# Head-group fold of a cross-attention kernel: loops written out, four weight slots, other PSUM banks and load order

## The diff under test

The loops over pairs of groups are written out on every engine, with constants for g. The query/key/value weights use the four slots of the buffer that the expert weights use later (`RS = 4`), and the expert loads follow in the same ring. The value products go to `bankS` instead of the second half of `bankP`, and keys have semaphores of their own (`k_ps`, `kt_ok`), so query products wait for the keys' split alone. Group 0's query weights are the second load of the queue; ScalarE splits their high part in two halves, VectorE writes the first low half, GpSimd the second. On TensorE the query products of group 0 now come before the keys and values of group 1. The statistics of x are spread over groups 2 to 5, two tiles each.

```diff
--- before.py
+++ after.py
@@ -203,14 +203,15 @@
         hid_ps = bankR[:, 0, :]
 
         ctx_ld, x_ld, const_ld = sem("ctx_ld"), sem("x_ld"), sem("const_ld")
-        kvq_ld = [sem(f"kvq_ld{i}") for i in range(2)]
+        kvq_ld = [sem(f"kvq_ld{i}") for i in range(RS)]
         kv1_ld = sem("kv1_ld")
         wo_ld = [sem(f"wo_ld{i}") for i in range(2)]
         ffn_ld = [sem(f"ffn_ld{i}") for i in range(RS)]
         prep = sem("prep")
         onerow_ok, tg_ok, made_ok = sem("onerow_ok"), sem("tg_ok"), sem("made_ok")
         gwhi_ok, gwlo_ok = sem("gwhi_ok"), sem("gwlo_ok")
-        kv_ps, k_hi, kv_sb = sem("kv_ps"), sem("k_hi"), sem("kv_sb")
+        k_ps, kv_ps, k_hi, kt_ok, kv_sb = sem("k_ps"), sem("kv_ps"), sem("k_hi"), sem("kt_ok"), sem("kv_sb")
+        wq0_hi, wq0_lo = sem("wq0_hi"), sem("wq0_lo")
         wq_hi, wq_lo = sem("wq_hi"), sem("wq_lo")
         a_ps, a_hi, a_lo = sem("a_ps"), sem("a_hi"), sem("a_lo")
         vo_ps, vo_hi, vo_lo = sem("vo_ps"), sem("vo_hi"), sem("vo_lo")
@@ -259,22 +260,28 @@
 
         @block.sync
         def _(sp):
-            def load_kvq(g, s):
-
-                sp.wait_ge(kv_ps, g - 1)
-                sp.wait_ge(wq_lo, g - 1)
-                sp.dma_start(raw_kvq[:, s, :], kvq[bass.ds(g, 1), :, :].rearrange("g p n -> p (g n)")).then_inc(kvq_ld[s], 16)
-
-            def load_wo(g, s):
-
-                sp.wait_ge(vo_ps, (g - 1) * 2)
-                sp.dma_start(raw_wo[:, s, :], wo[bass.ds(g, 1), :, :].rearrange("g p n -> p (g n)")).then_inc(wo_ld[s], 16)
+            def load_kvq(g):
+
+                if g >= RS:
+                    sp.wait_ge(kv_ps, g - RS + 1)
+                    sp.wait_ge(wq_lo, g - RS + 1)
+                if g == RS:
+                    sp.wait_ge(wq0_lo, 1)
+                sp.dma_start(raw_kvq[:, g % RS, :], kvq[g]).then_inc(kvq_ld[g % RS], 16)
+
+            def load_wo(g):
+
+                wait(sp, vo_ps, (g - 1) * 2)
+                sp.dma_start(raw_wo[:, g % 2, :], wo[g]).then_inc(wo_ld[g % 2], 16)
 
             def load_ffn(m):
 
                 if m >= RS:
                     sp.wait_ge(wf_lo, m - RS + 1)
-                s = (m + 2) % RS
+                else:
+                    sp.wait_ge(kv_ps, NG - RS + m + 1)
+                    sp.wait_ge(wq_lo, NG - RS + m + 1)
+                s = m % RS
                 sp.dma_start(raw[:, s, :], ffn[m]).then_inc(ffn_ld[s], 16)
 
             def store_x2(n):
@@ -282,32 +289,32 @@
                 sp.dma_start(x2d[cols(n), :], xn2[:, n % 2, :]).then_inc(x2_st[n % 2], 16)
 
             sp.dma_start(ctx_kv0[:, :], ctxT_kv0).then_inc(ctx_ld, 16)
+            sp.dma_start(raw_kvq[:, 0, 2 * HD:], kvq[0, :, 2 * HD:]).then_inc(kvq_ld[0], 16)
+            load_wo(0)
             sp.dma_start(raw_kvq[:, 1, 0:2 * HD], kvq[1, :, 0:2 * HD]).then_inc(kv1_ld, 16)
-            sp.dma_start(raw_kvq[:, 0, 2 * HD:], kvq[0, :, 2 * HD:]).then_inc(kvq_ld[0], 16)
             sp.dma_start(raw_kvq[:, 1, 2 * HD:], kvq[1, :, 2 * HD:]).then_inc(kvq_ld[1], 16)
-            sp.dma_start(raw_wo[:, 0, :], wo[0]).then_inc(wo_ld[0], 16)
             sp.dma_start(raw_wo[:, 1, :], wo[1]).then_inc(wo_ld[1], 16)
+            load_kvq(2)
             sp.dma_start(mask_u8[:, :], mask).then_inc(const_ld, 16)
             sp.dma_start(gates_sb[:, :], gates).then_inc(const_ld, 16)
             sp.dma_start(ident[:, :], ident_c).then_inc(const_ld, 16)
             sp.dma_start(before[:, :], before_c).then_inc(const_ld, 16)
             sp.dma_start(gw_sb[:, :], gwT).then_inc(const_ld, 16)
-            load_kvq(2, 0)
+            load_kvq(3)
             sp.dma_start(x_sb[:, :].rearrange("p (t d) -> p t d", d=D), x.rearrange("(t p) d -> p t d", p=P)).then_inc(x_ld, 16)
-            load_wo(2, 0)
-            load_kvq(3, 1)
-            load_wo(3, 1)
-            with sp.Fori(2, NG // 2) as it:
-                for s in range(2):
-                    load_kvq(it * 2 + s, s)
-                    load_wo(it * 2 + s, s)
-
-            load_ffn(0)
-            load_ffn(1)
-            sp.wait_ge(wq_lo, NG)
-            sp.wait_ge(kv_ps, NG)
-            for m in range(2, 6):
-                load_ffn(m)
+            load_kvq(4)
+            load_wo(2)
+            load_kvq(5)
+            load_wo(3)
+            load_kvq(6)
+            load_wo(4)
+            load_kvq(7)
+            for g in range(5, NG):
+                load_wo(g)
+                load_ffn(g - 5)
+            load_ffn(3)
+            load_ffn(4)
+            load_ffn(5)
             load_ffn(6)
             load_ffn(7)
             store_x2(0)
@@ -326,26 +333,31 @@
 
         @block.tensor
         def _(pe):
-            def keys_values(g, s, n):
-
-                if isinstance(g, int) and g == 0:
+            def keys_values(g):
+
+                s = g % 2
+                if g == 0:
                     pe.wait_ge(ctx_ld, 16)
                     w = ctx_kv0[:, NB * S:]
                 else:
-                    if isinstance(g, int) and g == 1:
+                    if g == 1:
                         pe.wait_ge(kv1_ld, 16)
                     else:
-                        pe.wait_ge(kvq_ld[s], (n + 1) * 16)
-                    w = raw_kvq[:, s, 0:2 * HD]
+                        pe.wait_ge(kvq_ld[g % RS], (g // RS + 1) * 16)
+                    w = raw_kvq[:, g % RS, 0:2 * HD]
                 wait(pe, kv_sb, g - 1)
-                pe.matmul(bankP[:, s, 0:NB * S], w[:, 0:HD], ctx_sb[:, :], start=True, stop=True)
-                pe.matmul(bankP[:, s, NB * S:], w[:, HD:], ctx_sb[:, :], start=True, stop=True).then_inc(kv_ps, 1)
-
-            def query_side(g, s):
-
-                pe.wait_ge(kv_sb, g + 1)
-                pe.wait_ge(wq_lo, g + 1)
+                pe.matmul(bankP[:, s, 0:NB * S], w[:, 0:HD], ctx_sb[:, :], start=True, stop=True).then_inc(k_ps, 1)
+                pe.matmul(bankS[:, s, 0:NB * S], w[:, HD:], ctx_sb[:, :], start=True, stop=True).then_inc(kv_ps, 1)
+
+            def query_side(g):
+
+                s = g % 2
+                pe.wait_ge(kt_ok, g + 1)
+                if g > 0:
+                    pe.wait_ge(wq_lo, g + 1)
                 for hh in range(2):
+                    if g == 0:
+                        pe.wait_ge(*((wq0_lo, 1) if hh == 0 else (wq_lo, 1)))
                     wait(pe, a_lo, (g - 1) * 2 + hh + 1)
                     for k in range(KD):
                         c = hh * D + k * P
@@ -353,9 +365,11 @@
                                     KT_hi[:, s, :], KT_lo[:, s, :], True, True)
                     mm.then_inc(a_ps, 1)
 
-            def output_side(g, s, n):
-
-                pe.wait_ge(wo_ld[s], (n + 1) * 16)
+            def output_side(g):
+
+                s = g % 2
+                pe.wait_ge(wo_ld[s], (g // 2 + 1) * 16)
+                pe.wait_ge(kv_sb, g + 1)
                 for pair in range(2):
                     wait(pe, vo_lo, (g - 1) * 2 + pair + 1)
                     for r in range(2):
@@ -364,15 +378,6 @@
                             mm = pe.matmul(bankR[hh * S:(hh + 1) * S, pair, r * D:(r + 1) * D], VT[:, s, b * S:(b + 1) * S],
                                            raw_wo[:, s, hh * D:(hh + 1) * D], start=True, stop=True)
                     mm.then_inc(vo_ps, 1)
-
-            def heads(it):
-                g = it * 2
-                keys_values(g + 1, 1, it)
-                query_side(g, 0)
-                output_side(g, 0, it)
-                keys_values(g + 2, 0, it + 1)
-                query_side(g + 1, 1)
-                output_side(g + 1, 1, it)
 
             def turn_x(b):
 
@@ -572,20 +577,19 @@
                 mm.then_inc(y_ps, 1)
 
 
-            keys_values(0, 0, 0)
-            heads(0)
-            with pe.Fori(1, NG // 2 - 1) as it:
-                heads(it)
+            keys_values(0)
+            query_side(0)
+            keys_values(1)
+            output_side(0)
+            for g in range(1, NG - 1):
+                keys_values(g + 1)
+                query_side(g)
+                output_side(g)
             pe.wait_ge(const_ld, 80)
-            it = NG // 2 - 1
-            keys_values(NG - 1, 1, it)
-            query_side(NG - 2, 0)
-            output_side(NG - 2, 0, it)
-            query_side(NG - 1, 1)
+            query_side(NG - 1)
             turn_x(0)
-            output_side(NG - 1, 1, it)
-
-            pe.wait_ge(onerow_ok, 1)
+            output_side(NG - 1)
+
             pe.wait_ge(bias_ok, 1)
             pe.wait_ge(kv_sb, NG)
             pe.wait_ge(a_lo, 2 * NG)
@@ -681,14 +685,20 @@
 
         @block.scalar
         def _(act):
-            def split_wq(g, s, n):
-                act.wait_ge(kvq_ld[s], (n + 1) * 16)
+            def split_wq(g):
+                act.wait_ge(kvq_ld[g % RS], (g // RS + 1) * 16)
                 wait(act, a_ps, (g - 1) * 2)
-                act.copy(w_hi[:, s, 0:2 * D], raw_kvq[:, s, 2 * HD:KVQ]).then_inc(wq_hi, 1)
-
-            def split_k(g, s):
```

(107 more changed lines are left out.)

## The computation

```python
x = x + tanh(g_xattn[0]) * xattn(layernorm(x), ctx, mask, Wq, Wk, Wv, Wo)
x = x + tanh(g_ffn[0]) * moe(layernorm(x), gate_w, w1, w3, w2, sw1, sw3, sw2)

def xattn(text, vision, mask, Wq, Wk, Wv, Wo):      # 16 query heads, 8 key/value heads of 128
    q = (text @ Wq).reshape(4, 256, 16, 128).transpose(0, 2, 1, 3)
    k, v = [(vision @ W).reshape(4, 64, 8, 128).transpose(0, 2, 1, 3) for W in (Wk, Wv)]
    k, v = repeat(k, 2, axis=1), repeat(v, 2, axis=1)
    attn = softmax(where(mask, einsum('bhtd,bhsd->bhts', q, k) / sqrt(128), -inf))
    return einsum('bhts,bhsd->bhtd', attn, v).transpose(0, 2, 1, 3).reshape(4, 256, 2048) @ Wo

def moe(x, ...):                                    # 1024 tokens of 256, 4 experts of 512, top 2
    combine = top2 weights of softmax(x @ gate_w.T)
    y = sum over e of combine[:, e] * ((silu(x @ w1[e].T) * (x @ w3[e].T)) @ w2[e].T)
    return y + (silu(x @ sw1.T) * (x @ sw3.T)) @ sw2.T   # shared expert of 256
```

## Where the time went without the edit

| what | value |
|---|---|
| median of 3 runs | 236.77 us (236.69 to 238.15) |
| span of the profiled execution | 235.1 us |
| TensorE (PE) busy | 215.9 us, 92% |
| VectorE (DVE) busy | 149.6 us, 64% |
| ScalarE (ACT) busy | 117.7 us, 50% |
| GpSimd (POOL) busy | 123.2 us, 52% |
| chain that ended last | PE 49%, DMA 24%, DVE 10%, issue 7% |
| first matmul | 3.50 us |
| first query products | 7.39 us |

### Its profile

The page is one execution under the profiler, slowest core; times in us unless marked ns, Lnnn a source line. Parts: engine busy times, 40 slices in busy tenths (PEclk is TensorE's granted clock), DMA queues, the critical chain, the costliest instruction groups (busy, mean ns, idle before and its releaser), DMA issues.

```text
span 235.1 us, 4680 instructions
## 1 busy us (share of the span) xinstructions
PE 215.9 (92%) x1474; PEld 185.7 (79%) x1474; DVE 149.6 (64%) x332; ACT 117.7 (50%) x232; POOL 123.2 (52%) x112
## 2 busy tenths in 40 slices
PE   4989999999999999999795999999999999999930
PEld 3667767788999899998674888898888898888920
DVE  0599879999979889798977793473333343343310
ACT  3576768726955566588224524433345334443220
POOL 2435222364689999889625104655446564463222
PEclk9999999999999999999999999999999999999995
DMA  6764528122132444241015202233332243222322
GB/s 193 243 217 141 164 113 260 56 67 67 41 118 68 156 159 156 91 155 48 0 47 158 89 3 45 49 54 62 52 62 45 45 65 69 47 47 25 42 25 25
DMA packets 12918, 20.98 MB, mean 89 GB/s; under 512 B 2048, under 2 KB 7808, under 8 KB 12896
## 3 DMA queue, kind: packets, MB, share of 16 engines
q1 hardware_dynamic: 9248, 15.71, 20.6%
q0 software_dynamic: 3648, 4.98, 12.9%
HBM read 16.10 MB, written 4.59 MB: 88 GB/s over the span
## 4 chain that ended last, share of the span: by engine, by line
PE 49%; DMA 24%; DVE 10%; issue 7%; ACT 4%; POOL 2%; POOLq 1%; SPq 0%; ACTq 0%; DVEq 0%
DMA out_dram<-probs,tok 20%; PE bankR L364 5%; PE bankQ L244 4%; PE bankS L244 4%; PE bankP L244 4%; PE bankQ L246 4%; PE bankQ L245 4%; PE bankP L246 4%; PE bankP L245 4%; DMA raw<-kvq_dram 3%; PE bankS L246 3%; PE bankS L245 3%; ACT probs L814 3%; PE bankR L411 2%; PE bankP L341 2%
## 5 line engine op out<-in xcount | busy, mean ns | idle before, releaser
L1437 POOL DMA_INDIRECT out_dram<-probs,tok x19 | 30.1, 1582 | 51.4 <-ACT probs L814 44.1
L1419 POOL TENSOR_TENSOR reg<-raw,reg 128x768 fp32r<-128x768 f32 x16 | 30.9, 1938 | 3.6 <-ACT reg L763 3.2
L1428 POOL DMA_INDIRECT probs<-x2d,tok x19 | 20.3, 1068 | 13.6 <-issue 10.8
L244 PE MATMUL bankS<-reg,hT 128*128 x76 | 21.7, 285 | 1.8 <-DVE hT L1220 1.8
L814 ACT ACTIVATE probs<-bankS,wgt_tab 128x256 f32<-128x256 f32 x14 | 6.6, 474 | 32.6 <-DMA out_dram<-probs,tok 27.5
L1220 DVE TENSOR_TENSOR hT<-bankR,hT 128x512 fp32r<-128x512 f32 x19 | 13.1, 691 | 15.2 <-ACT hT L798 15.1
L1387 POOL TENSOR_TENSOR w_lo<-raw,w_hi 128x512 fp32r<-128x512 f32 x8 | 10.4, 1301 | 23.0 <-ACT w_hi L687 23.0
L245 PE MATMUL bankS<-reg,hT 128*128 x76 | 21.6, 285 | 0.0
L246 PE MATMUL bankS<-reg,hT 128*128 x76 | 21.5, 283 | 0.0
L1211 DVE TENSOR_TENSOR gT_lo<-bankS,gT_hi 128x256 fp32r<-128x256 f32 x19 | 8.0, 423 | 20.6 <-ACT gT_hi L784 20.6
L1400 POOL TENSOR_TENSOR probs<-probs,rcp 128x1024 f32<-128x1024 f32 x8 | 15.2, 1906 | 4.8 <-DVE rcp L1002 4.6
(11 more groups left out here) (265 smaller groups left out, 674.6 us busy)
## 6 DMA issues: line engine op xcount, KB each, us to landing
raw<-ffn_dram SPq DMA_DIRECT2D x18, 384.0 KB, 3.2
raw<-kvq_dram SPq DMA_DIRECT2D x6, 384.0 KB, 3.3
probs<-wo_dram SPq DMA_DIRECT2D x8, 256.0 KB, 3.1
x_sb<-x_dram SPq DMA_DIRECT2D x1, 1024.0 KB, 6.2
x2d<-xn SPq DMA_DIRECT2D x8, 128.0 KB, 1.7
out_dram<-x_sb SPq DMA_DIRECT2D x8, 128.0 KB
raw<-kvq_dram SPq DMA_DIRECT2D x2, 256.0 KB, 3.7
probs<-x2d,tok POOLq DMA_INDIRECT x19, 2.9
```

What stands on the lines that cost most here:

```text
L244: eng.matmul(acc, l_hi, r_hi, start=start, stop=False, **kw)
L1419: pool.tensor_tensor(lo, raw[:, (m + 2) % RS, :], hi.bitcast(F32), ALU.subtract).then_inc(wf_lo, 1)
L1428: pool.indirect_dma_start(out=x_blk[:, i % 4, :], out_offset=None, in_=x2d[:, :], in_offset=bass.IndirectOffsetOnAxis(ap=tok[:, i:i + 1], ...
L1437: pool.indirect_dma_start(out=out[:, :], out_offset=bass.IndirectOffsetOnAxis(ap=tok[:, i:i + 1], axis=0), in_=y_blk[:, i % 4, :], in_offs ...
```

## On the chip

The kernel needs nearly the same time, 0.49% less.

| | before | after |
|---|---|---|
| median of 20 runs, us | 236.93 | 235.86 |
| ratio | | 0.9951, 95% interval 0.9927 to 0.9974 |
| span of the profiled execution, us | 235.1 | 235.6 |
| TensorE busy, us | 215.9 | 217.5 |
| first query products, us | 7.39 | 5.67 |

The change makes the kernel 0.5% faster, about 1.2 us by the ratio (0.6 to 1.7 by its interval). All ratios are estimated without the runs more than 1.5% above the fastest of their kernel, so they differ a little from the quotient of the medians.

The account below looks back on a forecast made before the run. The prediction took TensorE to set the pace of the fold, the preparation of eight head groups before the first scores. It summed 236.8 - 1.3 (waits for weights) + 0.2 (start) = 235.7 us and predicted 235.6 us, range 234.3 to 236.9.

Parts of the forecast that it names:

- all 1.3 us are won: In the fold, four slots remove TensorE's waits for weights at groups 3 and 6: 0.87 + 0.45 = 1.3 us, all counted as gain.
- the start gives nothing, charge 0.2 us: At the start, first query products come at about 6.4 us, first output products end at 11.3 to 11.8: 0.2 us charged.
- the loops cost nothing visible: In the fold, loops over groups cost nothing visible: groups without a wait for weights take 4.36 us inside them too.
- the sum passes on: After the fold, everything hangs on its end, so the sum reaches the kernel's end: 236.8 - 1.3 + 0.2 = 235.7 us.
- The strongest way to slower: At the start, idle TensorE stays at half pace through the first output products, ending at 14.4 us; kernel 238.5 us.

## Review

### Why the prediction was right, and where its steps were off

**The main cause.** The kernel became 0.5% faster (ratio 0.9951, 0.9927 to 0.9974) because TensorE, which sets the pace of the fold, no longer waits for the weights of the next head group: their loads leave earlier. In the kernel before, group 3 began 5.23 us after group 2 and group 6 4.81 us after group 5, both released by a DMA, where 4.36 us is the pace without a wait: 0.87 + 0.45 = 1.32 us. In the changed kernel no group waits for a load. That held in all four profiles with early loads: of the changed kernel, of the same kernel in a second run (0.9946), with the old start and banks put back (0.9948), and with the statistics step moved (0.9961). All four profiles with the load times of two slots had a wait somewhere: the kernel before, the same with two loads exchanged (0.9979), with its loops written out (0.9985), and the changed kernel with only its loads held back (0.9979). So the ratios fall into two groups as the waits do, 0.9946 to 0.9961 without and 0.9979 to 0.9985 with one, though the intervals of single kernels overlap.

**The margin is what the four slots buy.** With two slots and the old order a load leaves behind output weights that wait for the output products three groups back, at the earliest when the keys of the group just before it begin and up to 1.2 us later. That leaves 3.2 to 4.4 us until it is needed in the kernel before, and 3.8 us with written-out loops and the changed kernel's loads held back (left at 21.11, due at 24.94). The load of group 3 in the kernel before had 3.8 us, to 15.63:

```profile
11.82 0.38 SPq L266 DMA_DIRECT2D raw<-kvq_dram  x1
```

The loads of the kernel before took, from issue to landing,

```profile
DMA to landing us min/median/max: 3.0/3.3/4.6
```

so the median arrives in time and the tail doesn't (the 3.6 us at group 6 was late because it left late, below). The group that is hit differs: group 3 and 6 in the kernel before, group 3 with the loops written out, group 5 in the changed kernel with its loads held back. With four slots the load for group 5 left at 11.87 for products at 24.42, a margin of 12.5 us, and that for group 3 at 6.43 for products at 15.70, 9.3 us:

```profile
6.43 0.43 SPq L270 DMA_DIRECT2D raw<-kvq_dram  x1
...
11.87 0.42 SPq L270 DMA_DIRECT2D raw<-kvq_dram  x1
```

The loads did not become faster. Their median from issue to landing rose from 3.3 us in the kernel before to 4.8 us in the changed one, whose slowest took 8.4 us, and TensorE waited for none. From the profile page of the changed kernel (KB each, median us to landing):

```profile
raw<-kvq_dram SPq DMA_DIRECT2D x6, 384.0 KB, 4.8
```

By the Trainium skill, page "SBUF — State Buffer", section "The DMA setup-cost knee", a transfer takes about 2 us plus its bytes over 436 GB/s, which makes an estimate of 2.9 us for 384 KB. The fastest load here, 3.0 us, agrees; those that made TensorE wait took 3.6 to 4.8 us.

**The step "all 1.3 us are won" held for the waits.** The prediction counted both waits, 0.87 and 0.45 us, as gain. They went to zero. A new delay took 0.27 us back, which the prediction did not see; of the work on x it said only that it might bring a little more. The change spreads x's statistics over groups 2 to 5, so GpSimd's step for them (1.05 and 0.19 us) moved from 19.66 to 27.27 us, in front of the split of group 5's query weights. Query products of group 5 began at 29.93 instead of 29.56. With that step put behind the split, the interval between groups 6 and 7 fell from 4.63 to 4.36 us in the profile; the timed runs (0.9961, 0.9924 to 0.9998) are too coarse to show it.

**The step "the start gives nothing, charge 0.2 us" held in its sum and missed in its pieces.** TensorE's first query products began 1.72 us earlier (5.67 for 7.39) but the keys of group 2 at 11.33 for 11.27: the keys of group 1, which now follow, and the slow matmuls of the start ate it. The prediction had the first query products at about 6.4 with TensorE idle from 5.6; they came at 5.67 with hardly a gap, and all of them ran at the slow pace, for 2.72 us. That the end still fell where it was forecast (11.3 to 11.8) is in part luck: four profiles with the new start put it at 11.33, 11.57, 11.86 and 12.19, four with the old one at 11.27, 11.38, 11.54 and 11.71. The means differ by 0.26 us, near the charge of 0.2 and well within the spread. With the start and the banks put back alone the ratio was 0.9948.

**The step "the loops cost nothing visible" was wrong in one place.** The prediction took it from TensorE's pace, and there it was right: 4.36 us across its loop's turns and without a loop. It missed the engine that issues the loads. Across a turn of its loop two issues were 0.92 us apart, 0.43 when written out, and the load of group 6 was late by no more than that half microsecond. With the loops alone written out the wait of 0.45 us at group 6 was gone. So of the 1.32 us, 0.45 could be had from the queue's written-out code alone, in this one pair of executions, in which the ratio moved by 0.15% with an interval that holds 1; for the rest, the wait at group 3, the load had to leave earlier: with two loads of the kernel before exchanged it left at 8.95 instead of 11.82 us, and that wait was gone.

**The step "the sum passes on" held.** 1.32 - 0.06 - 0.27 = 0.99 us is the difference of the first scores, 42.70 to 41.71. The forecast gain of 1.1 us is near it because two errors nearly cancel: 0.2 us charged to the start where 0.06 showed, and 0.27 us not seen. The last gather ahead of the first scatter, 86 us later, was 1.03 us earlier, and in the profile with the old start and banks, whose clock did not fall, the whole span was 1.0 us shorter (234.1 for 235.1). So what TensorE gains in the fold arrived at the end undiminished in this pair.

**The strongest way to slower was seen in part.** It said that idle TensorE time at the start would keep it at half pace through the first output products and cost 3 us. In one profile of the changed kernel full pace did come late, and the keys of group 2 began at 12.19 us instead of 11.33; yet there the output products already ran at full pace, and in the timed runs beside it the kernel was still at 0.9946.

**Open.** The timed gain of each part alone (two loads exchanged 0.2%, loops written out 0.15%, loads held back 0.2% instead of 0.5%) has an interval that holds no change at all. How the 1.2 us divides between order, loops and slots rests on the traces, one execution for each kernel.

### What to carry to other kernels

Judge a ring of buffers by the margin of its loads (leave time against the time of need) beside the slowest landing that the trace shows, not the median: with 3.2 to 4.4 us of margin and landings of 3.0 to 4.8 us for the loads sent with it, each of the four profiles had a stall somewhere, and where one was removed by exchanging two loads, another group waited. Look at the engine that issues loads when a loop is written out, as its turn can be the lateness itself. When small work is moved off a busy engine's early slots, check what it now stands in front of on the helper engine.

### What the runs showed of the hardware

The granted clock fell to 0.51 at 128 us in one profile of the changed kernel and stayed at 1.00 there in another profile of the same program and in one of the kernel before. With the loads held back it fell too (0.50 from 130 to 131.5 us; last gather and first scatter 13.30 us apart). With the old start and banks TensorE did the same work before it (busy 0.40 us of 126 to 128) and nothing fell:

```profile
126.00:128.00 2.00, 0.40 (x4) 0.19 (x3) 1.86 (x7) 0.56 (x2) 0.18 (x2) 1.00 0.46 147
128.00:131.50 3.50, 3.50 (x20) 2.98 (x20) 2.70 (x13) 2.35 (x4) 0.93 (x1) 1.00 0.47 152
```

So a single profile can hide or fake a difference of 1.5 us. The timed runs do not exclude that the change makes the drop more frequent: a mean granted clock of 0.983 or less stands beside 14 of the 56 runs of the changed kernel and its two variants with early loads, and beside 4 of the 58 runs of the kernel before whose clock is on record. By the Trainium skill, page "TensorE: Matmul & The Clock Gate", section "What's actually happening", the array's clock is gated between 1.2 and 2.4 GHz by how busy TensorE has been; the 0.51 after a mostly idle stretch agrees, and the two profiles with the same idle stretch and different clocks show that the stretch alone does not decide.

At the start matmuls of the fold ran 0.21 us apart until between 8.2 (kernel before) and about 10.2 us (second profile of the changed kernel), though the granted clock read 1.00 from 0 to 10 us, and 0.12 us apart afterwards. In the first profile of the changed kernel that moment came at about 8.6 us, so it differs between executions of one program.
